# The slot table's scatters tied to the score pieces, and the late shared columns in the ring of gathered rows

**Profile.** How to read it: one execution, slowest core, us unless ns; L and a number is a source line. 1 busy time by engine, 2 the same in 40 slices (tenths; PEclk the granted TensorE clock), 3 DMA queues, 4 the chain that set the end, 5 groups by cost and what they waited for, 6 DMA issues and landing times.

```text
span 1187.9 us, 26402 instructions
## 1 busy us (share of the span) xinstructions
PE 996.1 (84%) x8634; PEld 523.5 (44%) x8634; DVE 863.0 (73%) x1790; ACT 653.6 (55%) x1219; POOL 581.7 (49%) x529
## 2 busy tenths in 40 slices
PE   2877515999989898999898989898989898999875
PEld 1545302444444444544444445444444454444433
DVE  5888787888877767687767676767676767677543
ACT  4777500554545666467665754665667545666441
POOL 6433207777661565456565653565656625554000
PEclk9888855999999999999899999999999999999889
DMA  5988726223242444354445443645353526343802
GB/s 168 284 280 280 246 68 209 67 69 97 70 108 79 99 75 99 67 105 85 89 79 103 71 103 57 112 74 104 64 118 65 117 28 127 54 70 55 173 2 35
DMA packets 99485, 126.41 MB, mean 106 GB/s; under 512 B 24874, under 2 KB 83515, under 8 KB 98835
## 3 DMA queue, kind: packets, MB, share of 16 engines
q0 software_dynamic: 41632, 60.79, 28.3%
q1 hardware_dynamic: 57730, 63.99, 18.0%
HBM read 71.63 MB, written 57.80 MB: 109 GB/s over the span
## 4 chain that ended last, share of the span: by engine, by line
PE 58%; DVE 12%; issue 8%; ACT 3%; DMA 3%; SPq 1%; POOL 0%; ACTq 0%; DVEq 0%
PE gup L1227 12%; PE pvp L1155 11%; PE outs L1254 9%; DVE part L1320 7%; PE smp L1111 6%; PE turn L1239 5%; PE stp L1136 4%; PE outs L1162 4%; PE turn L1202 2%; PE smp L1094 2%; DVE sg L1372 1%; ACT XC L1507 1%; DVE hf L1377 1%; ACT th L1496 1%; DVE probs L1418 1%
## 5 line engine op out<-in xcount | busy, mean ns | idle before, releaser
L1490 ACT ACTIVATE probs<-stp 128x1024 f32<-128x1024 f32 (+1 forms) x320 | 300.1, 938 | 280.3 <-PE stp L1136 275.6
L1320 DVE TENSOR_REDUCE part<-smp 128x2 f32<-128x256 f32 (+2 forms) x372 | 345.9, 951 | 44.1 <-PE smp L1094 26.7
L1227 PE MATMUL gup<-gu_w,XC 128*128 (+1 forms) x1248 | 228.6, 320 | 12.1 <-DVE hf L1377 11.4
L954 POOL DMA_INDIRECT XG<-xrow_d,slots x144 | 146.7, 1019 | 79.4 <-issue 40.2
L961 POOL DMA_INDIRECT out<-Y,slots x72 | 117.8, 1636 | 138.5 <-ACT Y L1523 104.4
L1254 PE MATMUL outs<-dn_w,h 88*128 (+1 forms) x1248 | 180.6, 277 | 0.1
L961 POOL DMA_INDIRECT acc_d<-Y,slots x72 | 115.3, 1602 | 114.8 <-ACT Y L1523 96.7
L1155 PE MATMUL pvp<-probs,Vs 128*32 128x512 f32 (+3 forms) x1536 | 165.1, 502 | 1.9 <-DVE probs L1418 1.6
L1372 DVE SCALAR_TENSOR_TENSOR sg<-th,gup 128x176 f32<-128x176 f32 x208 | 70.0, 337 | 127.5 <-ACT th L1496 123.7
L1227 PEld LDWEIGHTS gup<-gu_w,XC 128*128 128x128 f16 x1248 | 115.4, 99 | 82.0 <-issue 27.5
L943 POOL DMA_INDIRECT slot_d<-entry,slot_i x128 | 126.5, 989 | 44.0 <-issue 44.0
(11 more groups left out here) (172 smaller groups left out, 1114.9 us busy)
## 6 DMA issues: line engine op xcount, KB each, us to landing
rb<-rsum_d SPq DMA_DIRECT2D x60, 128.0 KB
Ks<-k_d SPq DMA_DIRECT2D x96, 64.0 KB
Qs<-q_d SPq DMA_DIRECT2D x96, 64.0 KB
v_d<-V SPq DMA_DIRECT2D x8, 544.0 KB, 4.4
Vs<-v_d SPq DMA_DIRECT2D x16, 272.0 KB, 3.1
acc_d<-YA SPq DMA_DIRECT2D x1, 4224.0 KB
X<-L_attn_x POOLq DMA_DIRECT2D x8, 512.0 KB, 4.7
xrow_d<-XR SPq DMA_DIRECT2D x8, 512.0 KB, 4.8
```

Of the source, the lines that this page charges most:

```text
L954: pool.indirect_dma_start(XG[:, q].rearrange("p a c t -> p (a c t)"), None, s.xrow_d, bass.IndirectOffsetOnAxis(ap=slots[:, r, 0:1], axis= ...
L1227: last = pe.matmul(gup[:, 0:2 * I], XC[:, x % 2, a, h], weights_of(s.gu_w, e, b, h, slice(0, 2 * I)), start=n == 0, stop=n == 5)
L1320: last = dve.tensor_reduce(part[:, g % 2, k0 // CH, :, j, t], banks[:, :, col:col + w], AX.X, ALU.max)
L1490: act.activation(to, of, ACT.Exp, scale=float(DK) ** -0.5 / QS ** 2).then_inc(exp_done, 1)
```

**Timings so far.**

- median of 3 runs: 1190.91 us (1189.57 to 1192.15)
- the profiled execution: 1189.52 us, span 1187.9 us
- mean granted clock of TensorE: 0.939
- busy share of the span: PE 84%, DVE 73%, ACT 55%, POOL 49%
- 128 scatters of the slot table (POOL, L943): 126.5 us busy, 44.0 us idle between them
- 144 gathers (POOL, L954): 146.7 us busy, mean 1019 ns
- PE waiting for DMA of the maxima (nm): 9.0 us in 3 waits, longest 4.3 us
- 4 merges of acc_d into out (POOL queue, L991): issued from 1095.97 us

**Task.**

```python
xn = layernorm(x)                                    # (4, 1024, 256)
q, k, v = (split_heads(xn @ W + b) for W, b in (Wq, bq), (Wk, bk), (Wv, bv))
attn = softmax(mask(q @ k.T / 4)) @ v                # causal, per batch and head
scores = softmax(xn @ gate_w.T)                      # (4096, 16)
topk_w, topk_idx = top_k(scores, 4)                  # weights divided by their sum
y  = sum over the 4 chosen e of  w_e * (silu(xn @ w_gate[e]) * (xn @ w_up[e])) @ w_down[e]
y += (silu(xn @ sw_gate) * (xn @ sw_up)) @ sw_down   # shared, hidden width 2 x 176
out = x + attn @ Wo + bo + y
```

**Modification.** GpSimd waits before every third scatter of the slot table, from the fourth on, until as many score pieces have been through the exponential as there were threes of scatters before it. The columns of the last 8 shared tiles are loaded into the 8 buffers of XG, each once TensorE has turned the rows of one of the last 8 routed units, and TensorE reads them there; XC then serves the first 24 shared tiles and the routed units. The results of these 8 tiles are kept in YA, the buffer of the attention output, after the additions of the batch before have left it, so VectorE's waits for those additions move from the last attention output to these results.

```diff
@@ -809,9 +809,6 @@
         wop = outs[:, 1]
         early = smp[:, 1, 0:D]
         last_tiles = [stp[:, 0, 0:D], stp[:, 1, 0:D], gup[:, 0:D], turn[:, 0:D]]
-
-        YS = XG[:, :, :, :, :].rearrange("p g a c t -> p (g a c t)").bitcast(F32).rearrange("p (t d) -> p t d", t=KT)
-
         SLOTS = 20
         ST = TT - KT
         SU = ST * SH
@@ -923,6 +920,7 @@
         xg_in = [sem(f"xg_in{i}") for i in range(GB)]
         xc_in = [sem("xc_in0"), sem("xc_in1")]; xs_in = [sem("xs_in0"), sem("xs_in1")]
         sel_made = sem("sel_made"); floored = sem("floored"); inverted = sem("inverted"); spread = sem("spread")
+        late_in = [sem(f"late_in{i}") for i in range(GB)]
         xp_done = sem("xp_done"); xc_done = sem("xc_done"); gu_done = sem("gu_done"); th_done = sem("th_done")
         sg_done = sem("sg_done"); hf_done = sem("hf_done"); hT_done = sem("hT_done"); hh_done = sem("hh_done"); hl_done = sem("hl_done")
         y_done = sem("y_done"); yo_done = sem("yo_done"); added = [sem("added0"), sem("added1")]; merged = sem("merged"); cleared = sem("cleared"); masked = sem("masked")
@@ -940,6 +938,8 @@
             pool.dma_start(s.out[T:T + P, :], YA[:, 0]).then_inc(added[0], 16)
 
             for i in range(TT * TOPK):
+                if i >= 3:
+                    pool.wait_ge(exp_done, i // 3)
                 pool.indirect_dma_start(s.slot_d, bass.IndirectOffsetOnAxis(ap=s.slot_i[:, i:i + 1], axis=0),
                                         s.entry[:, i, :], None).then_inc(scattered, 16)
             pool.wait_ge(scattered, 16 * TT * TOPK)
@@ -1022,9 +1022,13 @@
 
             def shared_columns(t):
                 if t >= 2:
-                    sp.wait_ge(gu_done, SH * (t - 1) if t < ST else SU + UT - 1 + t - ST if t < ST + 2 else
-                               SH * (t - 1) + UT)
+                    sp.wait_ge(gu_done, SH * (t - 1))
                 sp.dma_start(XC[:, t % 2].rearrange("p a c t -> p (a c t)"), s.xcol_d[t]).then_inc(xc_in[t % 2], 16)
+
+            def late_columns(t):
+
+                sp.wait_ge(xp_done, UT - GB + t - ST + 1)
+                sp.dma_start(XG[:, t - ST].rearrange("p a c t -> p (a c t)"), s.xcol_d[t]).then_inc(late_in[t - ST], 16)
 
             def shared_rows(t):
                 if t >= 2:
@@ -1036,14 +1040,11 @@
                 sp.dma_start(s.out[t * P:(t + 1) * P, :], Y[:, t % YB]).then_inc(out_st[t % YB], 16)
 
             def after_first(v):
-                u = shared_of(v)
-                if u is None:
-                    if v >= SU + UT - 2:
-                        shared_columns(ST + v - (SU + UT - 2))
-                elif u % SH == SH - 1:
-                    t = u // SH + 2
-                    if t < ST or ST + 2 <= t < TT:
-                        shared_columns(t)
+                if v < SU and v % SH == SH - 1 and v // SH + 2 < ST:
+                    shared_columns(v // SH + 2)
+                r = v + 1 - SU
+                if UT - GB <= r < UT:
+                    late_columns(ST + r - (UT - GB))
 
             def after_second(v):
                 if 0 < v <= SU and (v - 1) % SH == SH - 1:
@@ -1216,15 +1217,20 @@
                 if u is not None:
                     x = u // SH
                     if u % SH == 0:
-                        pe.wait_ge(xc_in[x % 2], 16 * (x // 2 + 1))
+                        if x < ST:
+                            pe.wait_ge(xc_in[x % 2], 16 * (x // 2 + 1))
+                        else:
+                            pe.wait_ge(late_in[x - ST], 16)
+                    columns = XC[:, x % 2] if x < ST else XG[:, x - ST]
                 else:
                     x = v - SU
                     pe.wait_ge(xc_done, x + 1)
+                    columns = XC[:, x % 2]
                 e = expert_of(v)
                 n = 0
                 for a, b in PASSES:
                     for h in range(HC):
-                        last = pe.matmul(gup[:, 0:2 * I], XC[:, x % 2, a, h], weights_of(s.gu_w, e, b, h, slice(0, 2 * I)),
+                        last = pe.matmul(gup[:, 0:2 * I], columns[:, a, h], weights_of(s.gu_w, e, b, h, slice(0, 2 * I)),
                                          start=n == 0, stop=n == 5)
                         n += 1
                 last.then_inc(gu_done, 1)
@@ -1385,8 +1391,9 @@
             def shared_out(t):
                 if t >= ST:
                     dve.wait_ge(y_done, SH * (t + 1) + UT)
-                    dve.wait_ge(xp_done, UT)
-                    dve.tensor_scalar(YS[:, t - ST], yp, 1.0 / (HS * WS), None, ALU.mult).then_inc(yo_done, 1)
+                    if (t - ST) % (KT // 2) == 0:
+                        dve.wait_ge(added[0], 16 * (adds_before_half(B - 2, (t - ST) // (KT // 2)) + 1))
+                    dve.tensor_scalar(YA[:, t - ST], yp, 1.0 / (HS * WS), None, ALU.mult).then_inc(yo_done, 1)
                     return
                 dve.wait_ge(y_done, SH * (t + 1))
                 dve.wait_ge(xs_in[t % 2], 16 * (t // 2 + 1))
@@ -1397,18 +1404,18 @@
 
             def attention_out(b, t):
                 dve.wait_ge(wo_done, b * KT + t + 1)
+                if b == B - 1:
+                    with_shared(t, early)
+                    return
                 if t % (KT // 2) == 0:
                     dve.wait_ge(added[0], 16 * (adds_before_half(b - 1, t // (KT // 2)) + 1 if b else 1))
                     dve.wait_ge(cleared, 32)
-                if b < B - 1:
-                    dve.tensor_copy(YA[:, t], wop).then_inc(ya_done, 1)
-                else:
-                    with_shared(t, early)
+                dve.tensor_copy(YA[:, t], wop).then_inc(ya_done, 1)
 
             def with_shared(t, bank):
 
                 dve.wait_ge(yo_done, ST + UT + t + 1)
-                dve.tensor_tensor(YA[:, t], bank, YS[:, t], ALU.add).then_inc(ya_done, 1)
+                dve.tensor_tensor(YA[:, t], bank, YA[:, t], ALU.add).then_inc(ya_done, 1)
 
             def mask_probs(g, st):
 
@@ -1466,7 +1473,6 @@
             out_chunk(NG - 1, 1)
             shared_out(TT - 1)
             normalise_last(1)
-            dve.wait_ge(added[0], 16 * (adds_before_half(B - 2, 1) + 1))
             for i in range(KT // 2):
                 dve.wait_ge(wo_done, TT - KT // 2 + i + 1)
                 with_shared(KT // 2 + i, last_tiles[i])
```

**Outcome.** The kernel now needs 0.64% more time.

| | before | after |
|---|---|---|
| median | 1192.15 us (21 runs, 1181.51 to 1199.09) | 1199.32 us (21 runs, 1190.14 to 1205.49) |
| ratio | | 1.0064, 95% interval 1.0041 to 1.0086 |
| the profiled execution | 1189.52 us, span 1187.9 us | 1206.05 us, span 1204.4 us |
| mean granted clock in it | 0.939 | 0.923 |

The change made the kernel slower by 0.64% by the ratio of the runs; the medians lie 7.2 us apart. The two profiled executions lie 16.5 us apart, more than the medians: that of after is just slower than the slowest of its 21 runs, and that of before is faster than 16 of its 21, so the spans themselves are not compared, only stretches and waits.

The account below looks back on a forecast made before the run. TensorE was taken to bound the kernel where the change acts. Standing of 3 to 9 us plus 0 to 2 us of clock, less about 0.5 us, gave +6 us: 1196.5 us, range 1190.0 to 1202.0.

Parts of the forecast that it names:

- the bound hardly binds after the first exponential: Scatters beside the score pieces: a piece takes about 3.1 us, three scatters need 3.8 to 4.0 us of GpSimd.
- the scatters end between 366 and 373 us: Scatters of the slot table: the other 125 take 159 to 166 us, ending there against 347.6 us before the change.
- the first exponential was put 3 us behind the arrival of the row maxima at the queries: Start of the held scatters: row maxima arrive at 204.0 us, so the first exponential ends near 207 us.
- the first rows come near 375 to 381 us: After the last scatter: first gather starts 5.75 us after that scatter starts, its rows arrive about 3 us later.
- make TensorE stand 3 to 9 us: First turn of gathered rows, at 371.8 us before: slack of some 16 us is overdrawn, so TensorE waits 3 to 9 us.
- 0 to 2 us more for a dropped clock: After TensorE's standing: its clock likely drops for some microseconds, adding 0 to 2 us.
- the scatters might slow the start: Start, where TensorE waits 4.3 us for maxima: if scatters slow it and the stall is under 2 us, 1189 us; faster 0.12.
- the late columns: Loads for the last shared tiles: TensorE loses 0.2 us for them in all, so loading earlier returns almost nothing.

**Why the prediction was right.**

The main cause: the fourth scatter of the slot table now waits 24.4 us for the first exponential, so the last one goes out at 367.5 us instead of 346.6 us, the first gathered rows come late, and TensorE, which bounds the kernel there, stands 7.2 us at the first turn of gathered rows. With the bound on the scatters alone (at most three per score piece) the kernel took 1205.85 us against 1196.95 us for the kernel before on the same chip, ratio 1.0072; with the whole change but its first 24 scatters free it took 1193.95 us, without that wait. With every bound five score pieces later the last scatter moved by 16.8 us, the wait grew by 16.8 us to 24.0 us, and the kernel took 1216.56 us.

The prediction was 1196.5 us, within 1190 and 1202, from 1190.91 us: 5.6 us more. Measured were 1199.32 us, 7.2 us over the 1192.15 us of the kernel before in the same runs. Point by point:

- That the bound hardly binds after the first exponential, and that the scatters end between 366 and 373 us: right. The one wait for an exponential is the 24.4 us before the fourth scatter. From there GpSimd needed 1.32 us per scatter ((367.51 - 204.12) / 124), so three took 3.95 us and a score piece took about 3.0 us ((366.22 - 202.83) / 55, first to 56th exponential): the bound never held again. The last scatter ended at 368.5 us. One term was too long: the first exponential was put 3 us behind the arrival of the row maxima at the queries, near 207 us, and ended 1.7 us behind it, at 203.9 us; the arrival itself came 1.9 us earlier in this execution.
- That the first rows come near 375 to 381 us (its own terms add up to 374 to 381), use up the some 16 us that lay before between the landing of the rows and their use, and make TensorE stand 3 to 9 us: right in the mechanism. The scatters end 20.9 us later than before, the rows landed at 375.8 us, and the wait was 7.2 us. That the wait falls well inside the range is in part luck. The prediction has TensorE need the rows at 371.8 us, as in the trace before; by that, rows at 375.8 us cost 4.0 us. In this execution TensorE was ready for them at 368.6 us already. With the bound alone it was ready at 372.0 us and stood 4.8 us, and in a second profile of the whole change it was ready at 370.6 us and stood 7.0 us.
- 0 to 2 us more for a dropped clock: about right. The next stretch of the same work ran at a granted clock of 0.74 and took 10.75 instead of 8.44 us, 2.3 us more; in the second profile of the whole change it was 1.4 us more.
- That the scatters might slow the start, so that holding them back pays: no. VectorE's 24 reductions there took 20.86 us before and after. The last step of issuing the maxima took 1.74 us before and 1.32 us after, but also 1.26 us with the first 24 scatters free and 1.70 us with the bound alone: it does not follow the scatters. Nor does TensorE's wait for these maxima, 4.3 us before: with the scatters held back it was 3.7 us after, 4.3 us with the bound alone, and with them running it was 3.9 us with the first 24 free.
- That the late columns (the loads of the last 8 shared tiles into the ring of gathered rows) return almost nothing, about 0.5 us with all else: not settled. TensorE lost only 0.2 us for them, and that is what the trace gives back. Alone, though, they took 1191.98 us against 1196.95 us (ratio 0.9957, interval 0.9931 to 0.9984); with their loads issued as late as before the ratio was 0.9979, interval 0.9944 to 1.0014. If they return some microseconds, no wait shows where; the spread between runs of one kernel is of that size. The sums do not decide it either. After, standing and clock less the 0.7 us that TensorE waits at that turn before make 8.8 us (7.2 + 2.3 - 0.7), more than the 7.2 us between the medians; with the bound alone they make 6.4 us (4.8 + 2.3 - 0.7), less than the 8.9 us between its medians.

**What to carry to other kernels.**

A bound on background work has two effects, the rate and the start; read both against the first consumer. Here the rate never mattered, since the issuing engine needed 3.95 us for what the bound allowed in about 3.0 us, but tying the fourth of 128 scatters to the first exponential moved the whole series by some 21 us, and the consumer had 16 us to spare. Count the slack of such a series from its last item through every transfer that hangs on it, here three DMAs of 2.1 to 2.9 us in a row, up to the turn at which the busiest engine first needs it. And a profile that names an exponential before a scatter does not show that the bound held: here 7 of 8 such waits were 0.30 us, the same gap as before scatters with no wait at all.

**What had not been expected of the hardware.**

The same program's time goes with the clock it is granted: 29 runs of the kernel before on one chip went from 1187.01 us (mean granted clock 0.943) to 1204.59 us (0.925), and over the 29 the correlation of time and clock is -0.83. Which of the two moves the other is not shown. From the turn of the fourth group's maxima to that of the last group's, TensorE did the same work with nearly the same waits in both profiled executions, yet was busy 661 us before and 671 us after, at granted clocks of 0.98 and 0.97. Windows of that stretch and of the rest (start:end, length, then busy us of PE, PEld, DVE, ACT and POOL, clock, DMA share, GB/s), before:

```profile
377.90:1098.94 721.04, 661.14 (x5928) 344.45 (x5927) 521.97 (x951) 443.79 (x825) 383.61 (x290) 0.98 0.45 84
1098.94:1187.90 88.96, 63.97 (x417) 34.19 (x417) 38.29 (x77) 28.14 (x46) 3.12 (x3) 0.89 0.36 70
```

After:

```profile
384.22:1112.50 728.28, 671.20 (x5929) 348.16 (x5927) 521.56 (x951) 443.82 (x825) 382.90 (x290) 0.97 0.45 84
1112.50:1204.40 91.90, 67.40 (x417) 35.17 (x417) 38.34 (x77) 28.22 (x46) 3.10 (x3) 0.85 0.32 62
```

That is 7.2 us in the middle and 2.9 us in the last stretch which the change does not explain. Between the same two points as in the middle one, the three kernels without the stall took 723.4 us (late columns alone), 730.1 us (the same, loaded late) and 730.7 us (24 free scatters), and the three others with it 724.0 us (bounds five pieces later), 726.8 us (the whole change again) and 730.3 us (the bound alone): the stretch does not go with the stall. An effect of a few microseconds in a kernel of this length is read from a wait and its stretch, or from many runs, not from two profiled executions.
